# Layer 0's attention: queries swapped by ScalarE, scales in one transfer, heads' outputs turned on TensorE

## The diff under test

The swap: ScalarE copies the projected queries three times out of PSUM, once straight and twice by halves into the other 64 partitions. The scales: repeated to 128 rows in the input array, so one transfer instead of eight broadcasts, and a block of packed weights is asked for one unit earlier. The outputs: TensorE turns them against an identity into a slot of the scores' ring, in the unit after the split, and ScalarE copies them to SBUF.

```diff
         USES = [("ask", 0), ("ask", 1)]
-        for u in range(len(UNITS)):
-            USES += [("piece", 2 * u), ("piece", 2 * u + 1)]
-            if u in ASK:
-                USES.append(("ask", ASK[u]))
+        for k in range(STEPS):
+            if k <= LAST:
+                USES += [("piece", 2 * k), ("piece", 2 * k + 1)]
+                if k in ASK:
+                    USES.append(("ask", ASK[k]))
+            USES += [("turn", u) for u in split(k)]
...
             kind, what = USES[n - NS]
-            pe.wait_ge(s["probs_done" if kind == "piece" else "qraw_in"], what + 1)
+            pe.wait_ge(s[{"piece": "probs_done", "ask": "qraw_in", "turn": "ot_in"}[kind]], what + 1)
+
+        def turned(n):
+
+            return S[n % NS][:, 0:2 * DH].bitcast(F16)
...
-            def swap_queries(m):
-                w = CH * len(GROUPS[ASKS[m][0]])
-                sp.wait_ge(s["qraw_in"], m + 1)
-                for a, b in ((0, 64), (64, 0)):
-                    sp.dma_start(qswap[a:a + 64, 0:w], qraw[b:b + 64, 0:w]).then_inc(s["swap_in"], 16)
-
             def load_block(b):
                 if b >= 1:
                     sp.wait_ge(s["unpacked"], 2 * b)
                 sp.dma_start(raw[:], io["packed"][b]).then_inc(s["raw_in"], 16)
-                for a in range(8):
-                    sp.dma_start(scl[16 * a:16 * (a + 1)],
-                                 io["scales"][b, a:a + 1].broadcast_to([16, 3, P])).then_inc(s["scl_in"], 16)
+                sp.dma_start(scl[:], io["scales"][b]).then_inc(s["scl_in"], 16)
...
-            def turn_output(u):
-                w = 2 * len(sides(u))
-                if u >= 3:
-                    sp.wait_ge(s["y_step"], u - 2)
-                sp.wait_ge(s["o_split"], u + 1)
-                sp.dma_start_transpose(oT[:, u % 3, 0:w], orow[:, u % 2, 0:w * DH]).then_inc(s[f"ot_in{u % 3}"], 16)
...
-                if k % 8 == 0 and 1 <= k // 8 < NBLK:
-                    load_block(k // 8)
+                if k % 8 == 7 and k // 8 + 1 < NBLK:
+                    load_block(k // 8 + 1)
...
+            def turn_output(u):
+                w = 2 * len(sides(u))
+                n = USE["turn", u]
+                pe.wait_ge(s["o_split"], u + 1)
+                slot_free(pe, n)
+                for i in range(w):
+                    ins = pe.transpose(turned(n)[:, P * i:P * (i + 1)], orow[:, u % 2, DH * i:DH * (i + 1)], ident16[:])
+                ins.then_inc(s["o_turned"], 1)
...
                 for u in weighed(k):
                     weigh(u)
+                for u in split(k):
+                    turn_output(u)
...
-                act.copy(qraw[:, 0:w], S[USE["ask", m] % NS][:, 0:w]).then_inc(s["qraw_in"], 1)
-
+                src = S[USE["ask", m] % NS]
+                act.copy(qraw[:, 0:w], src[:, 0:w])
+                for a, b in ((0, 64), (64, 0)):
+                    ins = act.copy(qswap[a:a + 64, 0:w], src[b:b + 64, 0:w])
+                ins.then_inc(s["qraw_in"], 1)
+
+            def take_turned(u):
+                w = 2 * len(sides(u)) * DH
+                act.wait_ge(s["o_turned"], u + 1)
+                if u >= 3:
+                    act.wait_ge(s["y_step"], u - 2)
+                act.copy(oT[:, u % 3].rearrange("p i n -> p (i n)")[:, 0:w], turned(USE["turn", u])[:, 0:w]).then_inc(s["ot_in"], 1)
...
             for k in range(STEPS + 1):
                 for g in finished(k - 1):
                     take_tiles(g)
+                for u in split(k - 1):
+                    take_turned(u)
                 if 1 <= k <= LAST + 1:
...
-        "packed": np.stack(packed, axis=2), "scales": np.stack(scales, axis=2),
+        "packed": np.stack(packed, axis=2), "scales": np.repeat(np.stack(scales, axis=2), 16, axis=1),
```

More of the change, by code:

```diff
@@ L350, in attention0_phase @@
         sign = spare[:, 12 * P:15 * P].bitcast(U16).rearrange("p (m n) -> p m n", m=3)
+        ident16 = sb("ident16", [P, P], F16)
         S = [ps(f"S{i}", [P, HALF]) for i in range(NS)]
@@ L353, in attention0_phase @@
         Y = ps("Y", [P, 2, D])
-        names = ("scores_done negmax_ready probs_done rows_high rows_low o_done o_free o_split y_step "
+        names = ("scores_done negmax_ready probs_done rows_high rows_low o_done o_free o_split o_turned ot_in y_step "
                  "y_free q_done qraw_in qraw_free q_ready rope_in rope_done raw_in scl_in fields_ready "
-                 "unpacked acc_out dve pool swap_in")
-        s = {n: sem(n) for n in names.split() + [f"pt_in{i}" for i in range(NPT)] + [f"ot_in{i}" for i in range(3)]}
+                 "unpacked acc_out dve pool ident_set")
+        s = {n: sem(n) for n in names.split() + [f"pt_in{i}" for i in range(NPT)]}
         block = ctx.enter_context(nc.Block())
@@ L395, in weighed, with split @@
             return [k - LAG] if 0 <= k - LAG <= LAST else []
+        def split(k):
+            return [k - LAG - 1] if 0 <= k - LAG - 1 <= LAST else []
         def projected(k):
@@ L465, in _ @@
             load_block(0)
-            swap_queries(0)
-            swap_queries(1)
             for k in range(STEPS + 1):
[L469 to L472, removed]
                 if 1 <= k <= LAST + 1:
@@ L495, in rotate @@
                     pool.wait_ge(s["qraw_in"], m + 1)
-                    pool.wait_ge(s["swap_in"], 2 * 16 * (m + 1))
                     for x, y in ((straight, cos), (crossed, sin)):
@@ L514, in unpack @@
                 if nib == 0:
-                    pool.wait_ge(s["scl_in"], 8 * 16 * (b + 1))
+                    pool.wait_ge(s["scl_in"], 16 * (b + 1))
                     own(pool.tensor_scalar(scl[:], scl[:], WSCALE * 2.0 ** 14, None, ALU.mult))
@@ L527, in split_output @@
                 if u >= 2:
-                    pool.wait_ge(s[f"ot_in{(u - 2) % 3}"], 16 * ((u - 2) // 3 + 1))
+                    pool.wait_ge(s["o_turned"], u - 1)
                 high, low = (orow[:, u % 2, a * w:(a + 1) * w] for a in range(2))
@@ L601, in project @@
                 w = len(sides(u))
-                pe.wait_ge(s[f"ot_in{u % 3}"], 16 * (u // 3 + 1))
+                pe.wait_ge(s["ot_in"], u + 1)
                 if j == 0 and g > 0:
@@ L613, in _ @@
             ask(1)
+            pe.wait_ge(s["ident_set"], 1)
             for k in range(STEPS):
@@ L719, in take_queries @@
                     act.wait_ge(s["qraw_free"], m)
-                act.copy(qraw[:, 0:w], S[USE["ask", m] % NS][:, 0:w]).then_inc(s["qraw_in"], 1)
+                src = S[USE["ask", m] % NS]
[9 more added lines that the diff above has]
+                act.copy(oT[:, u % 3].rearrange("p i n -> p (i n)")[:, 0:w], turned(USE["turn", u])[:, 0:w]).then_inc(s["ot_in"], 1)
+            act.copy(ident16[:], mem.ident[:]).then_inc(s["ident_set"], 1)
             take_queries(0)
```

## The computation

```python
def _L0_attn_ref(x, gamma, Wq, Wkv, Wo):
    ...
    q = (xn @ Wq).reshape(b, n, h, dh).transpose(0, 2, 1, 3)
    kv = xn @ Wkv
    k, v = (kv[..., :dh], kv[..., dh:])
    ...
    q = q * cos + _rotate_half(q) * sin
    k = k * cos + _rotate_half(k) * sin
    q = q * scale
    sim = jnp.einsum('bhid,bjd->bhij', q, k)
    causal = jnp.triu(jnp.ones((n, n), dtype=bool), k=1)
    ...
    attn = jax.nn.softmax(sim, axis=-1)
    out = jnp.einsum('bhij,bjd->bhid', attn, v)
    out = out.transpose(0, 2, 1, 3).reshape(b, n, h * dh)
    return out @ Wo
...
    x = L0_attn_x
    xn = _layernorm(x, axis=-1)
    s = _L0_attn_ref(xn, L0_attn_gamma, L0_attn_Wq, L0_attn_Wkv, L0_attn_Wo)
    g = _silu(_L0_ffn_ref(xn, ...))
    x = x + s * g
    # then layer 1 in the same way
```

## Where the time went without the edit

| | |
|---|---|
| median time | 2394.98 us |
| profiled execution: time, span | 2388.77 us, 2387.0 us |
| busy: PE, DVE, ACT, POOL | 82%, 74%, 47%, 45% of the span |
| hardware DMA queue | 745162 packets, 271.68 MB, 58.0% of 16 engines |
| granted clock, mean | 0.933 |

### Its profile

How to read it: one execution, slowest core, us unless ns; L and a number is a source line. 1 busy time by engine, 2 the same in 40 slices (tenths; PEclk the granted TensorE clock), 3 DMA queues, 4 the chain that set the end, 5 groups by cost and what they waited for, 6 DMA issues and landing times. The chain is left out here.

```text
span 2387.0 us, 43348 instructions
## 1 busy us (share of the span) xinstructions
PE 1954.7 (82%) x17023; PEld 1256.7 (53%) x17023; DVE 1774.5 (74%) x2860; ACT 1123.5 (47%) x1446; POOL 1066.1 (45%) x890
## 2 busy tenths in 40 slices
PE   2588889887989899888869999675898899987677
PEld 1356667666767677676645555432334555542333
DVE  7588979797888798887847777576875555667883
ACT  1165656455555565555614444240354555554345
POOL 4446656676656677666320000264771000025651
PEclk9899999999999999999979999885899999998999
DMA  5199999999999999999981000025305534622321
GB/s 175 27 162 167 172 166 173 165 178 170 175 173 174 165 180 177 169 176 165 176 264 43 0 0 0 19 106 132 107 20 125 152 105 132 154 83 72 99 85 37
DMA packets 757641, 299.48 MB, mean 125 GB/s; under 512 B 686114, under 2 KB 741462, under 8 KB 755786
## 3 DMA queue, kind: packets, MB, share of 16 engines
q1 hardware_dynamic: 745162, 271.68, 58.0%
q0 software_dynamic: 12288, 25.21, 3.7%
HBM read 82.64 MB, written 46.33 MB: 54 GB/s over the span
## 5 line engine op out<-in xcount | busy, mean ns | idle before, releaser
L1552 DVE TENSOR_REDUCE s_pmax<-s_MX 128x1 f32<-128x512 f32 (+3 forms) x640 | 365.2, 606 | 182.3 <-PE s_MX L1336 87.5
L698 ACT ACTIVATE a_probs<-a_S,a_negmax 128x1024 f32<-128x1024 f32 (+7 forms) x384 | 318.7, 863 | 312.3 <-DVE a_negmax L644 215.3
L1482 ACT ACTIVATE s_PT<-s_ST 128x1024 f32<-128x1024 f32 (+3 forms) x320 | 278.9, 896 | 360.0 <-PE s_ST L1355 197.5
L659 DVE TENSOR_TENSOR a_rows<-a_probs,a_rows 128x1024 f16<-128x1024 f32 x272 | 442.8, 1667 | 3.5 <-ACT a_rows L706 3.5
L576 PE MATMUL a_S<-k_part,acc 128*128 128x512 f16 (+3 forms) x1920 | 388.8, 351 | 16.7 <-POOLq L510 10.5
L595 PE MATMUL a_O<-v_part,x 128*128 128x129 f16 x4368 | 282.6, 226 | 88.7 <-DVE a_out L653 47.1
L706 ACT CAST a_rows<-a_probs 128x1024 f16<-128x1024 f32 x272 | 278.0, 1048 | 116.0 <-DMA x<-a_rows 77.8
L595 PEld LDWEIGHTS a_O<-v_part,x 128*128 128x128 f16 x4368 | 268.1, 101 | 102.6 <-DVE a_out L653 51.4
L1229 POOL DMA_INDIRECT xT<-ye,take x128 | 131.4, 1027 | 404.7 <-DMA ye<-s_res 320.1
L1333 PE MATMUL s_MX<-s_ks,s_qs 102*128 102x512 bf16 (+3 forms) x640 | 226.3, 373 | 98.7 <-DVE s_pmax L1552 76.1
L642 DVE TENSOR_REDUCE a_piecemax<-a_S 128x1 f32<-128x1024 f32 (+7 forms) x256 | 252.9, 988 | 60.2 <-PE a_S L576 40.5
(11 more groups left out here) (199 smaller groups left out, 3178.1 us busy)
## 6 DMA issues: line engine op xcount, KB each, us to landing
a_qswap<-a_qraw SPq DMA_DIRECT2D x60, 256.0 KB, 4.0
xe<-zeros SPq DMA_DIRECT2D x8, 1024.0 KB, 17.4
s_rows<-xe SPq DMA_DIRECT2D x32, 256.0 KB, 3.1
ye<-s_res SPq DMA_DIRECT2D x32, 256.0 KB, 2.2
s_qs<-qd SPq DMA_DIRECT2D x96, 64.0 KB
s_wg<-in_gate SPq DMA_DIRECT2D x32, 192.0 KB, 3.3
s_wu<-in_up SPq DMA_DIRECT2D x32, 192.0 KB, 3.8
s_wd<-in_down SPq DMA_DIRECT2D x32, 192.0 KB, 4.1
```

Of the source, the lines that this page charges most:

```text
L659: v.tensor_tensor(rows[:, n % NR, HALF:], probs[:, n % NP, :], rows[:, n % NR, 0:HALF], ALU.subtract).then_inc(s["rows_low"], 1)
L698: ins = act.activation(probs[:, n % NP, here], S[USE["piece", n] % NS][:, here], ACT.Exp, bias=negmax[:, u % 4, e:e + 1])
L1482: act.activation(PT[:, u % 2, 2 * pr:2 * pr + 2, q0:CH], ST[pr][:, :, q0:CH], ACT.Exp).then_inc(s["exp_done"], 1)
L1552: ins = v.tensor_reduce(pmax[:, j % 2, hd, tt, r:r + 1], MX[n % 2][:, 0:w], AX.X, ALU.max)
```

## Measured

New time over old: 0.9728, so faster.

The changed kernel takes 2328.43 us (median of 4, 2327.27 to 2329.9), 0.9728 of the time before (95% interval 0.9711 to 0.9745), 66 us less. The span of its profiled execution is 2325.5 us, 61.5 less than before.

The account below looks back on a forecast made before the run. The prediction took TensorE to lead layer 0's attention, with waits for VectorE's output and for probabilities turned by a saturated DMA. Gains of 65 + 33 less costs of 32 + 15 gave 51 us, so 2344 us, range 2295 to 2390.

Parts of the forecast that it names:

- copies on ScalarE: Layer 0's attention: ScalarE gets two more 1.01 us copies per query group, one of at most 0.68 us per unit; has room.
- 65 of TensorE's 73.8 us of waiting for VectorE: Layer 0's attention: packed weights asked for one unit earlier and scales in one transfer take away 65 us of this wait.
- Eight transfers of scales made one: Packed-weight loads in layer 0's attention: one transfer replaces eight, counted within the 65 us together with the earlier load.
- 33 us from traffic of the swap and the output transposes: Layer 0's attention: taking both out of the saturated DMA removes half of TensorE's 66.1 us wait for turned probabilities.
- GpSimd's wait for the swapped queries: Layer 0's attention: this wait goes too, but isn't on the path; no gain counted for it.
- 32 us for turning on TensorE: Layer 0's attention: four added 128-column turns in each of 136 units, 59 ns each, cost 32 us.
- 15 us for waits on the ring of score slots: Layer 0's attention: the turn takes one of three score slots, so score pieces wait for exponentials and copies; 15 us allowed.

## Looking back

### Why the prediction was right, and where its sum was not

**The main cause.** SyncE issued every transfer of the attention in one order, and it was never free: before, its issues fill 911.7 of the 960 us from 120 to 1080 us, end to end, while VectorE's rows lay ready for a median of 6.0 us before SyncE came to their transpose. So the sum of its issues set the pace. By count and median the four largest kinds took about 963 us of an attention of about 1,100. Of them the change takes away 47 us (scales), 40 us (swap) and 214 us (output turns). That its order binds is shown by one pair of kernels. With the packed weights asked for one unit earlier and eight transfers of scales issued by SyncE the kernel takes 2393.8 us; with the same eight issued by ScalarE it takes 2340.2 us. After the whole change SyncE no longer sets the pace: it issues for 638.6 of 960 us and waits 308 us for VectorE's rows, while TensorE and VectorE are each busy 110 of 120 us. That is why 301 us less issue brought 66 us. The two edits of the loads together (packed weights asked for one unit earlier, scales in one transfer) brought 53 us of them, the swap by ScalarE on top of these 19 us, and the output turns took nothing off and probably gave some 7 us back.

**The forecast held:** 2344 us with a range of 2295 to 2390, against 2328.4; 51 us of gain forecast, 66 measured. The stage, the sign and the size are right, the mechanism is not: SyncE's issue isn't in the sum. Of its prices those of the copies on ScalarE (1.01 and 0.59 us) and of the turns on TensorE were right. The rest of the sum came near by luck: its first term came out 12 us too high and for another reason, its others together 24 us too low.

- **65 of TensorE's 73.8 us of waiting for VectorE, through both edits of the loads: near in size (53 us), wrong in its reason.** The prediction took the wait for late weights away and counted it as time. The load one unit earlier alone did take it away and changed nothing (ratio 1.0004, 0.9989 to 1.0019). TensorE's 73.8 us of waiting for VectorE fell to 8.2, and its waiting for transposes rose from 66.1 to 122.0 us. The prediction read the wait at its last releaser and took the time away there. It had written that the loads sit behind transposes in the one queue, but not asked whether that queue could run faster once VectorE no longer waited; it couldn't, since SyncE was issuing all the time.
- **Eight transfers of scales made one: named, but given no price of its own.** It was the larger half of the loads' gain. Alone, with the load as late as before, it brings 32 us (ratio 0.9868); with the earlier load 53 us (0.9776). Without it the earlier load is worth nothing, with it about 21 us.
- **33 us from traffic of the swap and the output transposes taken off "saturated" DMA engines: the wrong resource.** With the costs that the prediction gave them (32 and 15 us) these two edits should have lost 14 us; on top of the loads' edits they gained about 10 (2338.9 to 2328.4 us). The DMA share of 0.99 was no limit: with both edits of the loads the same 271.7 MB moved at a share of 1.04 and at 180 GB/s instead of 172 between 240 and 1080 us. What was short was the time to issue. The Trainium skill says in "DMA: Bandwidth & Descriptors", section "Issuing engines are not separate DMA queues", that issuing from several engines only saves the sequencer's time to start the transfer, "which is usually small relative to the DMA itself". The runs agree that this time is saved (the eight transfers' issue adds up to 57 us in the trace before, and moving it to ScalarE brought 54), but it wasn't small here: 0.42 us for a transfer that lands 1.8 us after its issue, 2.4 us for a transpose, and 2% of the kernel for moving 128 issues elsewhere.
- **GpSimd's wait for the swapped queries "isn't on the path", and so nothing for the swap beyond its traffic: wrong in its sum.** The swap's 68 transfers were in SyncE's order at 0.59 us each. With the swap by ScalarE added to the loads' edits the kernel went from 2338.9 to 2319.9 us, and SyncE's issue from 913.9 to 846.3 of 960 us. That GpSimd's wait had no part in these 19 us isn't shown: the same edit took both away.
- **32 us for turning on TensorE: right.** By the starts of the products a burst of four turns takes 0.22 us of TensorE's time, 56 ns a turn. There are 512 turns and not the forecast 544, which makes 29 us.
- **15 us for waits on the ring of score slots: mis-sized.** The trace after shows 52.7 + 28.1 = 81 us of TensorE waiting for slots. Not all of it is lost time, since other engines are near their limit as well: with the output turns put back on DMA and all else of the change kept, so that the ring has no third use, the kernel takes 2319.9 us (0.9699, 0.9683 to 0.9715) against the whole change's 0.9728 (0.9711 to 0.9745). So the turns bring nothing, though they free the most issue time of the three; by then the pace is set elsewhere. In that kernel VectorE is busy 116.7 of 120 us.
- **A term that was missing: the clock.** The granted clock in the attention was 0.94 to 0.98 before and 0.99 to 1.00 after. Its loss is visible behind each of VectorE's ten waits of over 4 us for packed weights. Behind one of them TensorE idles for 5.7 us, and the 48 products that follow take 5.22 us, where 48 of the same shape soon after take 2.88 us:

```profile
702.10 5.22 PE L595 MATMUL a_O<-v_part,a_PT 128*128 128x129 f16 x48 [5.71 <-DVE a_out L653]
710.52 2.88 PE L595 MATMUL a_O<-v_part,x 128*128 128x129 f16 x48
```

The windows of that stretch of the kernel before (us, busy time of TensorE, its weight loads, VectorE, ScalarE, GpSimd, then the granted clock):

```profile
696.00:702.00 6.00, 0.39 (x4) 0.10 (x2) 1.63 (x6) 0.90 (x1) 0.00 (x0) 0.85 0.33 90
702.00:707.00 5.00, 4.90 (x46) 4.90 (x47) 4.93 (x7) 2.26 (x3) 4.46 (x5) 0.50 0.83 137
707.00:713.00 6.00, 6.00 (x69) 4.52 (x67) 5.23 (x9) 3.34 (x5) 3.02 (x4) 1.00 1.00 198
```

0.50 is the lower of the two levels, 1.2 GHz. It follows the idle stretch, and in the next window the clock is back at 1.00. How much of the 66 us the clock gave back wasn't measured by itself: the kernel with the early load alone kept 0.96 on average and gained nothing. The gains don't follow the clock: with the scales in one transfer alone it stayed at 0.96 and the kernel gained 32 us, and the fastest kernel (2319.9 us) has 0.98, the whole change 1.00 (240 to 1080 us).

**What stays open.** Why a transpose of the probabilities holds SyncE for 1.3 us at the least and 2.4 in the median wasn't tried; the shorter median after (2.0 to 2.2 us) hints that part of it is other transfers being served. What the ring's waits cost by themselves wasn't measured apart from the turns. Issuing by ScalarE also puts the eight transfers into another hardware queue than the transposes. That SyncE's issue time counts, and not a common queue behind it, rests on the sums of issue.

### What to carry to other kernels

An engine that only issues transfers has no busy time in a profile's table, and can still set the pace: add up its issues, count times duration, look whether they stand end to end, and then at what it waits for. When the wait with the largest sum is taken away, ask for each engine behind it whether it can go faster, or the time comes back as another wait. Eight small transfers where one will do cost their issue, and an issue can be moved to an engine that has room.

### What the runs showed of the hardware that was not expected

- Eight transfers of 24 KB and one of 192 KB differ in SyncE's issue, 3.67 against 0.43 us, and in nothing else that the kernel's time shows: with the eight issued by ScalarE it is 2340.2 us, with the one issued by SyncE 2338.9.
- The DMA share of the profile can stand at 0.99 over the whole stage and still leave room: with less issue it read 1.04, at 5% more bytes per second.
- VectorE's subtraction of 128x1024 elements from SBUF takes 1209 ns at the least and 3397 at the most. Its median is 1409 ns before, 1897 ns after, 2050 ns with the turns back on DMA, 2050 ns with the scales in one transfer alone and 1408 ns with both edits of the loads. In the trace after, two of them, one behind the other, take 5.41 us while GpSimd multiplies in the same stretch:

```profile
613.69 5.41 DVE L660 TENSOR_TENSOR a_rows<-a_probs,a_rows 128x1024 f16<-128x1024 f32 x2
614.81 3.21 POOL L489 TENSOR_TENSOR a_qswap<-a_qswap,a_sin 128x1024 f32<-128x1024 f32 x1
```

  In all eight traces the subtractions that no record of GpSimd overlaps took at most 1227 ns (98 of the 272 after); every slower one has work of GpSimd beside it. That this work is the reason is read from the overlap, and no run isolated it. A faster kernel isn't the reason: the one of 2338.9 us has a median of 1408 ns, the one of 2359.5 us 2050.
